# Reordering the front of a cross-attention and feed-forward kernel: two softmax buffers, biases as loaded, scores first, last tile by halves

## The edit

The exponentials get two buffers, taken by tile number modulo 2, so `less_max(t)` waits for the mix of tile t-2 rather than t-1. The biases are loaded on ScalarE's queue and `take_qk` reads them with a broadcast; GpSimd's copy of them is gone. x tile 1 is loaded second. On TensorE the scores of tile 0 and the projection of tile 1 stand ahead of the transposes of Wv, Wo and the scales. On VectorE the statistics of tile 1 stand ahead of the first weight evacuation, and `take_w(1)`, `prepare` and `divide` stand in tile 0's round. ScalarE copies aT ahead of a weight conversion. The last tile of the front is normalised, transposed, copied and split in two halves of 256 columns, and the first gate matmuls wait for the first half alone.

```diff
-        e_sb = sb("e_sb", [P, 2, NC, D])
+        e_sb = sb("e_sb", [P, 2, 2, NC, D])
-        bqk_in = sb("bqk_in", [P, 2, D])
-        bqk = sb("bqk", [P, 2, NC, D])
+        bqk = sb("bqk", [P, 2, D])
@@ sync
             load_x(0)
+            load_x(1)
             load_ctx(0)
-            for m, v in enumerate((bq, bk)):
-                sync.dma_start(bqk_in[:, m, :],
-                               v.rearrange("(a o) -> a o", a=1).partition_broadcast(P)).then_inc(s_bias, 16)
-            load_x(1)
@@ gpsimd
             rstd(0, 0)
             rstd(0, 1)
-            pool.wait_ge(s_bias, 32)
-            pool.tensor_copy(bqk[:, :, :, :], bqk_in[:, :, :].unsqueeze(2).to_broadcast([P, 2, NC, D])).then_inc(s_bx, 1)
             rstd(0, 2)
@@ scalar
             load(s_wsm, wraw[:, 1, :], Wk)
+            for m, v in enumerate((bq, bk)):
+                load(s_bias, bqk[:, m, :], v.rearrange("(a o) -> a o", a=1).partition_broadcast(P))
             load(s_wsm2, wraw[:, 2, :], Wv)
...
-                if j >= 1:
+                take_a(j)
+                if 1 <= j < PRE - 1:
                     convert(j - 1)
-                take_a(j)
                 if j >= 1:
                     norm2(j - 1)
             take_x(PRE - 2)
-            norm2(PRE - 1)
-            take_x(PRE - 1)
+            convert(PRE - 2)
+            t = PRE - 1
+            act.wait_ge(s_nm[1], PRE)
+            act.wait_ge(s_full, slot["X", PRE - 3] + 1)
+            for h, done in enumerate((s_lastn, s_xn2)):
+                cols = slice(2 * h * P, (2 * h + 2) * P)
+                act.activation(xn2[:, t % 2, cols], x_sb[:, t, cols], ACT.Identity, bias=nm[:, 1, t:t + 1],
+                               scale=rs[:, 1, t:t + 1]).then_inc(done, 1)
+            for h, done in enumerate((s_lasthi, s_xhi)):
+                act.wait_ge((s_lastX, s_full)[h], (1, PRE)[h])
+                g = slice(2 * h, 2 * h + 2)
+                act.copy(xT[:, 0, 0, g, t * P:(t + 1) * P], blocks(RING_BANK + h)[:, g, :]).then_inc(done, 1)
             convert(PRE - 1)
@@ tensor, gate_up
-                    if it == 0:
+                    if n == 0:
+                        pe.wait_ge(s_free, PRE - 1)
+                        pe.wait_ge(s_lastlo, 1)
+                    elif it == 0:
...
+                if n == 0 and g == 2:
+
+                    pe.wait_ge(s_free, PRE)
@@ tensor, front
             project(0)
+            score(0)
+            project(1)
             pe.wait_ge(s_wsm2, 32)
...
-            score(0)
-            pe.wait_ge(s_qk, 2)
-            project(1)
...
             turn_x(PRE - 2)
-            turn_x(PRE - 1)
+            pe.wait_ge(s_free, PRE - 1)
+            for h, (n, done) in enumerate(((s_lastn, s_lastX), (s_xn2, s_full))):
+                pe.wait_ge(n, (1, PRE)[h])
+                for g in range(2 * h, 2 * h + 2):
+                    mm = pe.transpose(banks[:, RING_BANK + h, g * P:(g + 1) * P],
+                                      xn2[:, (PRE - 1) % 2, g * P:(g + 1) * P], ident[:, :])
+                mm.then_inc(done, 1)
@@ vector
             def less_max(t):
                 dve.wait_ge(s_mx, t + 1)
-                if t >= 1:
-                    dve.wait_ge(s_bM, t)
+                if t >= 2:
+                    dve.wait_ge(s_bM, t - 1)
...
+            stats(0, 1)
             take_w(0)
-            stats(0, 1)
             shift(0, 1)
-            dve.wait_ge(s_bx, 1)
+            dve.wait_ge(s_bias, 32)
             take_qk(0, 0)
             take_qk(0, 1)
             stats(0, 2)
-            take_w(1)
-            prepare()
             for j in range(PRE):
...
                 if j == 0:
-                    divide()
-                    dve.wait_ge(s_bvo, 64)
+                    take_w(1)
                 else:
                     residual(j - 1)
                 invert(j)
+                if j == 0:
+                    prepare()
+                    divide()
+                    dve.wait_ge(s_bvo, 64)
...
             take_qk(PRE, 0)
-            take_qk(PRE, 1)
             residual(PRE - 1)
             stats(1, PRE - 1)
             rest_x(PRE - 2)
             shift(1, PRE - 1)
-            rest_x(PRE - 1)
+            take_qk(PRE, 1)
+            for h in range(2):
+
+                dve.wait_ge((s_lasthi, s_xhi)[h], (1, PRE)[h])
+                g, cols = slice(2 * h, 2 * h + 2), slice((PRE - 1) * P, PRE * P)
+                dve.tensor_tensor(xT[:, 0, 1, g, cols], blocks(RING_BANK + h)[:, g, :],
+                                  xT[:, 0, 0, g, cols].bitcast(F32),
+                                  ALU.subtract).then_inc((s_lastlo, s_free)[h], 1)
```

More of the change, by code:

```diff
@@ L193, in xattn_ffn @@
         G_BANK, U_BANK, RING_BANK = (0, 2), (1, 3), 4
-        s_wsm, s_wsm2, s_bias, s_bx, s_bvo, s_sc, s_id, s_warm = (
-            sem(n) for n in ("s_wsm", "s_wsm2", "s_bias", "s_bx", "s_bvo", "s_sc", "s_id", "s_warm"))
+        s_wsm, s_wsm2, s_bias, s_bvo, s_sc, s_id, s_warm = (
+            sem(n) for n in ("s_wsm", "s_wsm2", "s_bias", "s_bvo", "s_sc", "s_id", "s_warm"))
         s_x = [sem(f"s_xin{t}") for t in range(NT)]
@@ L220, in xattn_ffn @@
             sem(n) for n in ("s_tanh", "s_gt", "s_uf", "s_h", "s_hi", "s_lo"))
+        s_lastn, s_lastX, s_lasthi, s_lastlo = (sem(n) for n in ("s_lastn", "s_lastX", "s_lasthi", "s_lastlo"))
         s_out = sem("s_out")
@@ L379, in weigh @@
                 pool.wait_ge(s_ri, t + 1)
-                e = e_sb[:, :, :, :].rearrange("p h c e -> p (h c) e")
+                e = e_sb[:, t % 2, :, :, :].rearrange("p h c e -> p (h c) e")
                 pool.tensor_tensor(e, e, ri[:, :].unsqueeze(2).to_broadcast([P, 2 * NC, D]), ALU.mult).then_inc(s_p, 1)
@@ L499, in power_of @@
                 act.wait_ge(s_sub, t + 1)
-                act.activation(e_sb[:, :, :, :], e_sb[:, :, :, :], ACT.Exp, scale=SCALE).then_inc(s_exp, 1)
+                act.activation(e_sb[:, t % 2, :, :, :], e_sb[:, t % 2, :, :, :], ACT.Exp, scale=SCALE).then_inc(s_exp, 1)
             def take_a(t):
@@ L640, in mix @@
                         h = NC * g + j
-                        mm = pe.matmul(banks[o, 6 + b, j * D:(j + 1) * D], e_sb[r, h % 2, h // 2, :], wT[r, 3, :],
+                        mm = pe.matmul(banks[o, 6 + b, j * D:(j + 1) * D], e_sb[r, t % 2, h % 2, h // 2, :], wT[r, 3, :],
                                        start=True, stop=True)
@@ L746, in _ @@
                 for r in HALVES:
-                    mm = pe.matmul(banks[r, 5, m * D:(m + 1) * D], wraw[:, m, :], ident[0:D, 0:D], start=True, stop=True)
+                    mm = pe.matmul(banks[r, 7, m * D:(m + 1) * D], wraw[:, m, :], ident[0:D, 0:D], start=True, stop=True)
             mm.then_inc(s_tr, 1)
@@ L829, in take_qk @@
                     dve.wait_ge(s_bS, t)
-                dve.tensor_tensor(qkT[:, b, :], banks[:, at + b, :],
-                                  bqk[:, :, :, :].rearrange("p m c o -> p (m c o)"), ALU.add).then_inc(s_qk, 1)
+                q = qkT[:, b, :].rearrange("p (m c o) -> p m c o", m=2, c=NC)
+                s = banks[:, at + b, :].rearrange("p (m c o) -> p m c o", m=2, c=NC)
+                dve.tensor_tensor(q, s, bqk[:, :, :].unsqueeze(2).to_broadcast([P, 2, NC, D]), ALU.add).then_inc(s_qk, 1)
             def scores(t):
@@ L848, in less_max @@
                 dve.wait_ge(s_mx, t + 1)
-                if t >= 1:
-                    dve.wait_ge(s_bM, t)
-                dve.tensor_tensor(e_sb[:, :, :, :], scores(t), heads(mx).unsqueeze(3).to_broadcast([P, 2, NC, D]),
+                if t >= 2:
+                    dve.wait_ge(s_bM, t - 1)
+                dve.tensor_tensor(e_sb[:, t % 2, :, :, :], scores(t), heads(mx).unsqueeze(3).to_broadcast([P, 2, NC, D]),
                                   ALU.subtract).then_inc(s_sub, 1)
@@ L855, in invert @@
                 dve.wait_ge(s_exp, t + 1)
-                dve.tensor_reduce(sm[:, :].rearrange("p (h c) -> p h c", h=2), e_sb[:, :, :, :],
+                dve.tensor_reduce(sm[:, :].rearrange("p (h c) -> p h c", h=2), e_sb[:, t % 2, :, :, :],
                                   AX_X, ALU.add).then_inc(s_sum, 1)
@@ L950, in take_w @@
                 m = slice(2 * i, 2 * i + 2)
-                dve.tensor_copy(wT[:, m, :], banks[:, 4 + i, 2 * i * D:(2 * i + 2) * D].rearrange(
+                dve.tensor_copy(wT[:, m, :], banks[:, 4 + 3 * i, 2 * i * D:(2 * i + 2) * D].rearrange(
                     "p (m o) -> p m o", m=2)).then_inc(s_wT, 1)
+            stats(0, 1)
             take_w(0)
-            stats(0, 1)
             shift(0, 1)
-            dve.wait_ge(s_bx, 1)
+            dve.wait_ge(s_bias, 32)
             take_qk(0, 0)
```

## What the kernel has to compute

```python
def _L0_xattn_ref(...):                     # B, D, L = 32, 64, 512; 8 heads of Lh = 64
    q = _proj(Wq, bq, x_query)              # einsum('oi,bil->bol', W, x) + b
    k = _proj(Wk, bk, x_key)
    v = _proj(Wv, bv, x_value)
    ...
    scores = jnp.einsum('hbdk,hbek->hbde', qh, kh) * scale
    p = jax.nn.softmax(scores, axis=-1)
    xh = jnp.einsum('hbde,hbek->hbdk', p, vh)
    x = xh.transpose(1, 2, 0, 3).reshape(B, D, L)
    return _proj(Wo, bo, x)
def _L0_ffn_ref(...):                       # weights 512x1792, 512x1792, 1792x512 as int32 0..15
    gate_proj = dequantize(gate_w, gate_s, gate_z, GROUP_SIZE, dt)   # (w - zeros) * scales, groups of 128
    up_proj = dequantize(up_w, up_s, up_z, GROUP_SIZE, dt)
    down_proj = dequantize(down_w, down_s, down_z, GROUP_SIZE, dt)
    gate = jax.nn.silu(jnp.dot(x, gate_proj))
    up = jnp.dot(x, up_proj)
    return jnp.dot(gate * up, down_proj)
x = x + _L0_xattn_ref(_layernorm(x, axis=-1), ctx_4096, ctx_4096, ...)
x = x + _L0_ffn_ref(_layernorm(x, axis=-1), ...)
```

## The kernel as it stood

| | |
|---|---|
| median of 3 runs | 457.63 us (455.16 to 460.8) |
| profiled execution | 456.85 us, its span 455.1 us |
| TensorE busy, whole span | 405.7 us (89%) |
| TensorE busy, 0 to 56 us | 29.65 us; granted clock 1.00, 1.00, 0.96, 0.69, 0.80, 0.54 in the stretches ending at 12, 18, 27, 36, 46 and 56 us |
| TensorE busy, 110 to 430 us | 310.15 of 320 us |

### Its profile

The page is one execution under the profiler, slowest core; times in us unless marked ns, Lnnn a source line. Parts: engine busy times, 40 slices in busy tenths (PEclk is TensorE's granted clock), DMA queues, the critical chain, the costliest instruction groups (busy, mean ns, idle before and its releaser), DMA issues.

```text
span 455.1 us, 10637 instructions
## 1 busy us (share of the span) xinstructions
PE 405.7 (89%) x4178; PEld 317.0 (70%) x4178; DVE 329.5 (72%) x581; ACT 332.4 (73%) x538; POOL 268.3 (59%) x264
## 2 busy tenths in 40 slices
PE   3557498897989889999999999999999999999994
PEld 2445366675666668777777877877777888888873
DVE  2957623897879785788888766877877666666676
ACT  2135589777868577878767878777878999888970
POOL 3263387767769654675646564656656555555561
PEclk9987589999999899999999999999999999999999
DMA  6986242775465200000200000000000000000003
GB/s 184 361 288 184 90 128 89 259 226 169 161 214 180 71 1 1 24 15 12 73 25 23 24 1 24 2 25 1 24 31 19 0 1 1 23 24 23 24 1 92
DMA packets 27140, 35.50 MB, mean 78 GB/s; under 512 B 2219, under 2 KB 18771, under 8 KB 27091
## 3 DMA queue, kind: packets, MB, share of 16 engines
q1 hardware_dynamic: 26642, 34.76, 23.4%
q10 hardware_dynamic: 320, 0.07, 0.1%
q0 software_dynamic: 128, 0.00, 0.0%
HBM read 30.63 MB, written 4.19 MB: 77 GB/s over the span
## 4 chain that ended last, share of the span: by engine, by line
PE 61%; POOL 15%; issue 10%; ACT 6%; DVE 5%; DMA 2%; SPq 0%; POOLq 0%; DVEq 0%; ACTq 0%
PE banks L708 17%; PE banks L710 16%; PE banks L721 8%; PE banks L722 8%; POOL t_sb L406 4%; POOL hr L419 3%; PE banks L612 3%; POOL hr L415 2%; ACT banks L529 2%; PE banks L630 2%; PE banks L622 2%; DMA x_sb<-in_x 2%; POOL wgu_in L399 1%; PE banks L641 1%; PE banks L652 1%
## 5 line engine op out<-in xcount | busy, mean ns | idle before, releaser
L529 ACT ACTIVATE banks<-banks,ratio 128x512 f32<-128x512 f32 x336 | 208.0, 664 | 42.5 <-PE banks L710 32.3
L708 PE MATMUL banks<-xT,wgu 128*128 128x512 f32 x448 | 183.5, 410 | 5.7 <-DVE t_sb L918 4.0
L933 DVE SCALAR_TENSOR_TENSOR yT<-banks,sd,yT 128x512 f32<-128x512 f32 x208 | 154.3, 747 | 45.5 <-PE banks L722 45.0
L710 PE MATMUL banks<-xT,wgu 128*128 128x512 f32 x448 | 176.1, 393 | 0.0
L406 POOL TENSOR_TENSOR t_sb<-t_sb,u_sb 128x512 f32<-128x512 f32 x56 | 72.3, 1290 | 102.4 <-DVE t_sb L918 102.4
L708 PEld LDWEIGHTS banks<-xT,wgu 128*128 128x128 f32 x448 | 84.8, 189 | 28.0 <-issue 4.2
L710 PEld LDWEIGHTS banks<-xT,wgu 128*128 128x128 f32 x448 | 85.0, 190 | 15.2
L721 PE MATMUL banks<-hr,wd 128*128 128x512 f32 x224 | 89.5, 399 | 5.7 <-DVE yT L933 2.6
L722 PE MATMUL banks<-hr,wd 128*128 128x512 f32 x224 | 87.7, 392 | 0.0
L419 POOL TENSOR_TENSOR hr<-t_sb,hr 128x512 fp32r<-128x512 f32 x56 | 72.4, 1293 | 5.1 <-ACT hr L551 0.7
L721 PEld LDWEIGHTS banks<-hr,wd 128*128 128x128 f32 x224 | 42.2, 188 | 21.0 <-DVE yT L933 10.0
(11 more groups left out here) (80 smaller groups left out, 377.4 us busy)
## 6 DMA issues: line engine op xcount, KB each, us to landing
x_sb<-in_x SPq DMA_DIRECT2D x16, 256.0 KB, 5.4
out<-x_sb SPq DMA_DIRECT2D x16, 256.0 KB, 2.3
wgu_in<-in_L_ffn_gate_w SPq DMA_DIRECT2D x7, 512.0 KB, 7.2
z_in<-in_L_ffn_gate_z SPq DMA_DIRECT2D x7, 512.0 KB, 4.5
wgu_in<-in_L_ffn_up_w SPq DMA_DIRECT2D x7, 512.0 KB, 6.2
z_in<-in_L_ffn_up_z SPq DMA_DIRECT2D x7, 512.0 KB, 4.6
wd_in<-in_L_ffn_down_w SPq DMA_DIRECT2D x7, 512.0 KB, 5.5
z_in<-in_L_ffn_down_z SPq DMA_DIRECT2D x7, 512.0 KB, 4.3
```

What stands on the lines that cost most here:

```text
L529: act.activation(banks[:, bank, :], banks[:, bank, :], ACT.Copy, scale=ratio[:, m, g, it:it + 1]).then_inc(done[n % 2], 1)
L708: pe.matmul(banks[:, bank, :], w, xT[:, c % 2, 0, g, :], start=g == 0, stop=False, skip_group_check=True)
L710: pe.matmul(banks[:, bank, :], w, xT[:, c % 2, 1, g, :], start=False, stop=True, skip_group_check=True).then_inc(full[n % 2], 1)
L933: dve.scalar_tensor_tensor(y, bank, sd[:, it, b:b + 1], y, ALU.mult, ALU.add).then_inc(s_free, 1)
```

## Forecast, written ahead of the run

The front before the first gate matmul (55.62 us) was taken as bound by hand-overs on which TensorE waits; 2.7 + 2.0 - 0.5 + 0.3 + 0.3 + 1.3 = 6.1 us of 457.6, predicting 451.5 us, range 447 to 456.5.

## On the chip

The edit hardly moved the run time (-0.44%).

| | before | changed |
|---|---|---|
| median | 458.48 us (20 runs) | 456.05 us (20 runs) |
| ratio, 95% interval | | 0.9956 (0.9935 to 0.9977) |
| profiled execution, its span | 456.85 us, 455.1 us | 455.21 us, 453.4 us |
| TensorE busy, whole span | 405.7 us | 407.7 us |

The kernel became faster by 0.44%, about 2.0 us (1.1 to 3.0 us); 6.1 us had been forecast. The single times of either kernel scatter over some 7 us, so a term of one microsecond can hardly be read from them; a trace shows it, but for one execution only. Means given further on leave out the few executions that were over 1.5% slower than the fastest of the same kernel.

What follows compares the result with a forecast made beforehand.

Steps and rivals of the forecast that it cites:

- the last tile by halves: End of the front, 52.18 to 55.62 us: about 2.1 us instead of 3.4 before the first gate matmul, 1.3 us less.
- The first evacuation of q and k by VectorE: Start of the front: with x tile 1 second and bias read directly, about 9.6 us instead of 12.35, 2.7 us less.
- The scale preparation moved behind the first inverse: With the second weight evacuation, off the path to the first maximum: 2.0 us less, 0.5 given back before tile 1's maximum.
- The second exponential buffer: Front rounds: removes VectorE's wait for the mix, but TensorE's order stays and moved preparation eats some; 0.3 us less.
- The copy of aT ahead of a weight conversion: In the front: the earlier copy adds up to half a us of gain, counted as 0.3 us.
- The rival that was named: Start: x tile 1 or bias landing at 10 us or later delays all projections; kernel near 459 us; no separate chance.

Runs made afterwards that it cites:

- the start put back: The changed kernel with its old load places, old TensorE and VectorE order to the first maximum, preparation ahead of it; 456.78 us, ratio 0.9986.

## Review

### Why the prediction was wrong in size

The direction was right, and the time measured (456.05 us) lies inside the stated range of 447 to 456.5 us, near its upper end; the gain forecast, 6.1 us, was three times the 2.0 us measured. **The main cause of the measured gain is the last tile by halves.** The stage from its normalisation to the first gate matmul went from 3.44 to 2.38 us. The halves alone, put into the kernel before, brought 0.35% (ratio 0.9965, 0.9939 to 0.9991, so 0.4 to 2.8 us), and with the last tile whole and all else changed the kernel took as long as before (ratio 1.0011, 0.9968 to 1.0054). The new start, the preparation's new place, the second buffer and the earlier aT, forecast at 4.8 us together, brought nothing that the times can show; more than 1.5 us lies outside the interval.

- *The last tile by halves, forecast at 1.3 us.* Nearly right, 1.06 us in the stage, and the one term that the times confirm. What it shortens ends directly in the first gate matmul, with no further hand-over of the front behind it.
- *The first evacuation of q and k by VectorE, forecast 2.7 us sooner.* In the changed kernel's trace it came 1.23 us sooner (12.35 to 11.12). Over the traces it stood at 9.56, 10.50, 11.05 and 11.12 us with the new start and at 11.16, 12.35, 12.61 and 12.68 us with the old one, so 1.6 us in the mean. The forecast had said that its 9.6 us hang on when the bias lands, and had no row for that: in the changed kernel the second bias released it at 11.12 us, and x tile 2, needed next, came at 12.7 us. The size differs by 1.6 us with the landing of the loads.
- *The scale preparation moved behind the first inverse, forecast as 2.0 us off the path with 0.5 us given back.* **This is the step that failed: the give-back was 3.3 us.** The first maximum came 2.86 us sooner (4.7 us forecast), but from the first to the second it then took VectorE 8.95 us (13.72 to 22.67) in place of 5.66 us (16.58 to 22.24), so the second came 0.43 us later than before. The preparation and the second weight evacuation had only been moved from one link of VectorE's chain to the next, and one of their instructions was held for 0.8 us by GpSimd there. The scores of tile 2 still came 1.12 us sooner: VectorE no longer waited 1.43 us for the mix of tile 0, as it had before. That is not all the second buffer's doing, as with a single buffer and the preparation in its new place VectorE did not wait for that mix either; nor is the wait fixed, being 0.21 us in the second trace of the kernel before. A better place would not have helped: with the preparation moved on into the rounds of tiles 1 and 2 VectorE reached the second maximum 3.8 us sooner, the scores of tile 2 started 0.17 us sooner, and the time stayed (ratio 0.9953 against 0.9956). TensorE, with a pause of 0.65 us and a mix and an apply of 1.13 us each, needed that long by itself.
- *The second exponential buffer, forecast at 0.3 us.* Small at the end, as forecast: with one buffer the ratio was 0.9977 (0.9945 to 1.0009), with two 0.9956 (0.9935 to 0.9977), which does not tell them apart. The forecast that the moved preparation would eat the wait for the mix of tile 0 came true with one buffer. At the scores of tile 3, ahead of which TensorE had idled just 0.33 us, more was gained than that: the round up to them took 7.5 to 9.3 us with two buffers and 9.4 to 10.2 us with one, over eight traces, of which 0.4 us of the 1.1 us is in pauses of TensorE.
- *The copy of aT ahead of a weight conversion, forecast at 0.3 us.* Not run alone. The conversion, moved behind the copy, now delays what follows on ScalarE: the projection of tile 4 waited 0.99 us for its normalised input, which it had not done before.
- *What no term held: the front gives leads back.* In the second trace of the kernel before the scores of tile 2 started 2.4 us sooner than in the first, 1.2 us of it by an earlier landing of x tile 1, and the first gate matmul came 0.06 us later. In between TensorE paused for 0.86, 1.38 and 1.39 us, against one pause of 1.83 us in the first, and its granted clock from 36 to 46 us was 0.67, against 0.80. With the new start and the halves the first gate matmul stood at 52.42, 53.67 (with a single buffer) and 54.64 us (with the late preparation). So the 3.2 us of the changed kernel's own trace is the good end of a spread; the average of the three, 53.6 us, is 2.0 us ahead of before. That this equals the gain in the times is partly luck, as behind the front the traces gain and lose too.
- *The rival that was named:* a bias or x tile 1 landing at 10 us or later was to push all projections past before's times and the kernel to 459 us. The condition came true, as the second bias released VectorE only at 11.12 us, and the consequence did not: x tile 1 was there for statistics at 5.55 us, the evacuation still came ahead of before's 12.35 us, and the late bias cost only part of the lead.

What stays open: in the changed kernel's trace another 1.05 us of lead goes between the sixth and seventh products of gate and up, with a granted clock of 0.83 from 100 to 110 us, and 0.77 us between the tenth and eleventh. The first loss happened in all six kernels that carry a part of the change and in neither trace of before, with the same matmuls in the same order, and at two equal phases with opposite outcomes (the sixth product at 106.20 us with the start put back and at 106.22 us before). Whether that is the change's doing or chance is not settled. For chance speaks that both traces of before are of executions 1.6 and 2.1 us shorter than that kernel's mean, and that the mean clocks of single executions run from 0.947 to 0.993. If it is chance, the traces of before flatter that kernel: with the last tile whole the first product came 1.1 us sooner than before and the last 1.0 us later. The Trainium skill, "TensorE: Matmul & The Clock Gate", Part 1, says that the clock gate's phase is not tied to the kernel's start, so that the same kernel meets it at different places from run to run. The spread of the times agrees; the six against two does not decide it.

### What to carry to other kernels

In a front where tiles pass between engines one by one, work moved to a later place on the same engine is a gain only if that engine idles there: follow the moved instructions to the next hand-over before counting them as gone. Here 2.9 us of lead at the first maximum became a delay of 0.4 us at the second. Then add up the receiving engine's own chain over the same round, with the durations that its rows show: where two chains are of like length, cutting one gives nothing. Work at the very end of such a front, where the long stage waits for one last tile, is different: splitting it in halves took 1.06 us from that stage, and alone 1.4 us (0.4 to 2.8 us) from the kernel's time. And where two traces of one kernel differ by two microseconds in the middle and not at all at the end, the middle is no measure of a gain.

### What the runs showed of the hardware that was not expected

- **A pause at a fixed place.** In all eight traces, of before (two), of the changed kernel and of five kernels with a part of the change, TensorE pauses inside the mix of tile 1 behind its 23rd matmul, with no semaphore to wait for, for 0.66 to 2.26 us. In the kernel with the halves alone:

```profile
31.38 0.57 PE L651 MATMUL banks<-wT,e_sb 64*64 64x64 f32 x23 [0.80 <-ACT v_sb L496]
34.21 0.50 PE L651 MATMUL banks<-wT,e_sb 64*64 64x64 f32 x9 [2.26 <-issue]
```

  In the second trace of before two more came, of 0.86 and 1.39 us. A place fixed by the count of instructions may be the fetch of the next block of them; the larger of two queues named "instruction" moved 33 packets and 0.54 MB in a run, some 16 KB each. The Trainium skill, "Runtime: NRT & Kernel Launch", section "Instruction fetch mechanics", has the same block of 16 KiB and calls the cost of crossing one mostly hidden. Here, with the DMA engines busy (share 0.73 from 27 to 36 us before), up to 2.3 us lay open, if the pauses are this fetch; that was not tested.

- **A VectorE instruction held by GpSimd.** The first step of the preparation with both inputs in SBUF took 0.27 us before and 1.07 us in the changed kernel, where GpSimd's product of the exponentials runs beside it:

```profile
17.77 1.04 POOL L378 TENSOR_TENSOR e_sb<-e_sb,ri 128x512 f32<-128x512 f32 x1 [3.33 <-DVE ri L878]
17.86 1.07 DVE L912 SCALAR_TENSOR_TENSOR ab<-sg 128x112 f32<-128x112 f32 x1
```

  and before, with no such product beside it:

```profile
15.06 0.27 DVE L893 SCALAR_TENSOR_TENSOR ab<-sg 128x112 f32<-128x112 f32 x1
```

  The instruction of 1.07 us ends 0.12 us after GpSimd's. It took that long in all four traces in which it starts beside GpSimd's product, and 0.27 us in the four in which it does not. The Trainium skill, "SBUF — State Buffer", section "SBUF: two separate sides", says that VectorE with two SBUF inputs and GpSimd hold their shared ports in turn, for a whole instruction each; the trace agrees. It is 0.8 us of the 3.3 us that VectorE gave back in that round.

- **A granted clock of 1.00 beside slow bursts.** In every trace the profile's granted clock reads 1.00 from the start up to a first fall (between 20 and 44 us; at 32 us in the changed kernel), and yet most bursts in that stretch are slow: the scores of tile 0 took 1.13 us in the changed kernel, as 32 matmuls of this size take later where the granted clock is 0.50, and the first 23 matmuls of the mix of tile 1 took 0.57 us, as at 1.00. So ahead of the first fall the durations say more than the granted clock. Why the two differ is open.
